# Attention kernel: ScalarE lays the transposed scores' mask, the transposed maximum moves to the bank of the sums, GpSimd adds the bias

## What was changed

Transposed scores (group t-1, two halves of four heads): the mask matmuls are left out. Instead ScalarE copies the transposed mask, `mask_n[:, 1]`, broadcast over four batch elements, to each of the four banks: for the first half (`lay_first`, N0 to N3 of ScalarE's list) at the end of the step before, and for the second half (`lay_second`, J0 to J3) in the middle of the step, each after VectorE has taken the row maxima from that bank. TensorE waits for all four. The very last group still gets its second mask by matmuls. The transposed maximum goes to part 1 of the bank `sum_ps`; the values of a group wait for it to have been read. The sums and the output projection start with `start=True` instead of adding to a cleared or biased bank, so VectorE's clearing and ScalarE's bias writes go, and GpSimd adds the bias to `o_sb` ahead of the statistics. In the lists TensorE's O3 moves ahead of V0, and ScalarE's take-outs O2, O3 move among the exponentials.

```diff
             def transpose_max(t):
                 pe.wait_ge(smax_twice, t + 1)
-                nc.tensor.transpose(sc_ps[0][:, 0, :], smax[:].rearrange("p i s j b -> p (i s j b)"),
-                                    identf[:]).then_inc(maxT_psum, 1)
+                nc.tensor.matmul(sum_ps[:, 1, :], smax[:].rearrange("p i s j b -> p (i s j b)"), identf[:], is_transpose=True,
+                                 start=False, stop=True, skip_group_check=True).then_inc(maxT_psum, 1)
-            def mask_scores_T(g, j, a):
-
-                if j == 0:
-                    pe.wait_ge(clo_ready, g + 1)
-                elif a:
-                    pe.wait_ge(smax_ready, UNITS * (g + 1) + HC)
+            def mask_scores_T(g, a):
+
+                if a:
+                    pe.wait_ge(laid_second, HC * (g + 1))
                 else:
                     pe.wait_ge(p_ready, UNITS * g + HC)
-                put_mask(mask_k)
+                    put_mask(mask_k)
             def scores_T(g, j):
...
+                if j == 0:
+                    pe.wait_ge(laid_first, HC * (g + 1))
...
+                if j == 0:
+                    pe.wait_ge(clo_ready, g + 1)
...
             def values(g, par, u):
...
+                if u == PAIR:
+                    pe.wait_ge(clo_ready, min(g + 2, STEPS))
...
-                    wait(pe, sum_cleared, g)
...
-                                          start=False, stop=True, skip_group_check=True)
+                                          start=(u == 0), stop=True, skip_group_check=True)
...
             def project_o(g, b):
...
-                pe.wait_ge(o_biased, G * g + b + 1)
+                if g >= STEPS - 2:
+                    pe.wait_ge(v_ready, 2 * STEPS)
+                    pe.wait_ge(o_ready, G * g + b - 1)
+                else:
+                    wait(pe, o_ready, G * g + b)
...
# TensorE
-            ORDER = ("Q0 Y0 Y1 Y2 Y3 N0 E0 Q1 R0 Q2 R1 K0 S0 O0 Q3 L0 O1 N1 E1 O2 L1 V0 O3 K1 S1 P0 P1 P2 P3 V1 "
+            ORDER = ("Q0 Y0 Y1 Y2 Y3 E0 Q1 R0 Q2 R1 K0 S0 O0 Q3 L0 O1 N1 E1 O2 L1 O3 V0 K1 S1 P0 P1 P2 P3 V1 "
                   "M0").split()
...
# ScalarE
+            def lay_first(t, i):
+
+                act.wait_ge(smax_ready, UNITS * t + HC + i + 1)
+                nc.scalar.activation(sc_ps[i][:], mask_n[:, 1].unsqueeze(1).to_broadcast([P, HC, N]),
+                                     ACT.Copy).then_inc(laid_first, 1)
...
-            def put_bias(g, b):
...
-                nc.scalar.activation(o_ps(g, b), bproj_sb[:], ACT.Copy, scale=OS * WS).then_inc(o_biased, 1)
...
-            ORDER = ("R0 Q0 R1 H0 R2 Y0 E0 E1 E2 Q1 E3 C0 B0 Q2 H1 R3 O0 H2 H3 B1 C1 Q3 O1 B2 E4 O2 E5 B3 E6 E7 "
-                  "L0 O3 V0 M0 A0 V1").split()
+            def lay_second(g, i):
+
+                act.wait_ge(smax_ready, UNITS * (g + 1) + i + 1)
+                nc.scalar.activation(sc_ps[i][:], mask_n[:, 1].unsqueeze(1).to_broadcast([P, HC, N]),
+                                     ACT.Copy).then_inc(laid_second, 1)
+            ORDER = ("R0 Q0 R1 H0 R2 Y0 E0 E1 E2 Q1 E3 C0 Q2 H1 R3 O0 H2 J0 H3 J1 C1 J2 Q3 J3 O1 E4 O2 E5 E6 "
+                  "O3 E7 L0 V0 N0 N1 N2 N3 M0 A0 V1").split()
...
# VectorE
-                nc.vector.memset(sum_ps[:, 0, :], 0.0).then_inc(sum_cleared, 1)
...
             def stats_o(g, b):
-                dve.wait_ge(o_ready, G * g + b + 1)
+                dve.wait_ge(o_biased, G * g + b + 1)
...
# GpSimd
+            def bias_o(g, b):
+                pool.wait_ge(o_ready, G * g + b + 1)
...
+                nc.gpsimd.tensor_tensor(o_sb[:, b], o_sb[:, b], bproj_sb[:], ALU.add).then_inc(o_biased, 1)
...
-            ORDER = ("C0 H0 H1 C1 H2 H3 C2 C3 X0 N0 W0 W1 W2 W3 K0 D0").split()
+            ORDER = ("C0 H0 H1 C1 A0 H2 H3 C2 C3 A1 A2 A3 X0 N0 W0 W1 W2 W3 K0 D0").split()
```

More of the change, by code:

```diff
@@ L195, in build @@
         o_biased = sem("o_biased")
-        sum_cleared = sem("sum_cleared")
+        laid_second = sem("laid_second")
         stats2 = sem("stats2")
@@ L209, in build @@
         pool_zero = sem("pool_zero")
+        laid_first = sem("laid_first")
         xg = x.rearrange("(g b) n d -> g n b d", b=G)
@@ L397, in transpose_max @@
                 pe.wait_ge(smax_twice, t + 1)
-                nc.tensor.transpose(sc_ps[0][:, 0, :], smax[:].rearrange("p i s j b -> p (i s j b)"),
-                                    identf[:]).then_inc(maxT_psum, 1)
-            def mask_scores_T(g, j, a):
-                if j == 0:
-                    pe.wait_ge(clo_ready, g + 1)
-                elif a:
-                    pe.wait_ge(smax_ready, UNITS * (g + 1) + HC)
+                nc.tensor.matmul(sum_ps[:, 1, :], smax[:].rearrange("p i s j b -> p (i s j b)"), identf[:], is_transpose=True,
[3 more added lines that the diff above has]
+                    pe.wait_ge(laid_second, HC * (g + 1))
                 else:
                     pe.wait_ge(p_ready, UNITS * g + HC)
-                put_mask(mask_k)
+                    put_mask(mask_k)
             def scores_T(g, j):
-                if g == 0 and j == 0:
-                    pe.wait_ge(pool_const, 6)
-                    pe.wait_ge(act_const, 3)
+                if j == 0:
+                    pe.wait_ge(laid_first, HC * (g + 1))
                 for b in range(G):
@@ L421, in scores_T @@
                                              start=False, stop=True, skip_group_check=True)
+                if j == 0:
+                    pe.wait_ge(clo_ready, g + 1)
+                if g == 0 and j == 0:
+                    pe.wait_ge(pool_const, 6)
+                    pe.wait_ge(act_const, 3)
+                for b in range(G):
                     for i in range(HC):
@@ L473, in project_o @@
                     for j in range(DC):
-                        mm = nc.tensor.matmul(o_ps(g, b), o[:, b, j], w[:, j], start=False, stop=True, skip_group_check=True)
+                        mm = nc.tensor.matmul(o_ps(g, b), o[:, b, j], w[:, j], start=(k == 0 and j == 0), stop=True,
+                                              skip_group_check=True)
                 mm.then_inc(o_psum, 1)
-            ORDER = ("Q0 Y0 Y1 Y2 Y3 N0 E0 Q1 R0 Q2 R1 K0 S0 O0 Q3 L0 O1 N1 E1 O2 L1 V0 O3 K1 S1 P0 P1 P2 P3 V1 "
+            ORDER = ("Q0 Y0 Y1 Y2 Y3 E0 Q1 R0 Q2 R1 K0 S0 O0 Q3 L0 O1 N1 E1 O2 L1 O3 V0 K1 S1 P0 P1 P2 P3 V1 "
                   "M0").split()
             FIRST = ("Q0 Q1 Q2 K0 S0 Q3 L0 L1 K1 S1 V0 V1 M0").split()
-            LAST = ("N0 Y0 Y1 Y2 Y3 E0 R0 N1 E1 O0 R1 O1 P0 P2 P1 P3 O2 Y0+ Y1+ Y2+ Y3+ O3 R0+ R1+ O0+ O1+ O2+ "
+            LAST = ("Y0 Y1 Y2 Y3 E0 R0 N1 E1 O0 R1 O1 P0 P2 P1 P3 O2 Y0+ Y1+ Y2+ Y3+ O3 R0+ R1+ O0+ O1+ O2+ "
                   "O3+").split()
@@ L498, in step @@
                 elif kind == "N" and e:
-                    mask_scores_T(t - 1, i, a)
+                    mask_scores_T(t - 1, a)
                 elif kind == "E" and e:
@@ L570, in max_high @@
                 wait(act, clo_ready, t)
-                nc.scalar.activation(cpart[:], sc_ps[0][:, 0, :], ACT.Copy, scale=max_flag[:, 0:1]).then_inc(chi_ready, 1)
+                nc.scalar.activation(cpart[:], sum_ps[:, 1, :], ACT.Copy, scale=max_flag[:, 0:1]).then_inc(chi_ready, 1)
+            def lay_first(t, i):
+                act.wait_ge(smax_ready, UNITS * t + HC + i + 1)
+                nc.scalar.activation(sc_ps[i][:], mask_n[:, 1].unsqueeze(1).to_broadcast([P, HC, N]),
+                                     ACT.Copy).then_inc(laid_first, 1)
             def exps(g, u):
@@ L597, in take_o @@
                 nc.scalar.activation(o_sb[:, b], o_ps(g, b), ACT.Copy, scale=1.0 / (OS * WS)).then_inc(o_ready, 1)
-            def put_bias(g, b):
[L600 to L606, removed]
-                nc.scalar.activation(o_ps(g, b), bproj_sb[:], ACT.Copy, scale=OS * WS).then_inc(o_biased, 1)
-            ORDER = ("R0 Q0 R1 H0 R2 Y0 E0 E1 E2 Q1 E3 C0 B0 Q2 H1 R3 O0 H2 H3 B1 C1 Q3 O1 B2 E4 O2 E5 B3 E6 E7 "
-                  "L0 O3 V0 M0 A0 V1").split()
-            FIRST = ("R0 R1 H0 H1 R2 R3 Q0 Q1 H2 H3 Q2 Q3 Z0 Z1 V0 V1 M0 L0").split()
-            LAST = ("Y0 E0 E1 E2 E3 C0 B0 B1 E4 E5 E6 E7 C1 O0 B2 O1 A0 B3 O2 Y0+ O3 B0+ B1+ C0+ C1+ O0+ B2+ "
-                  "O1+ B3+ O2+ O3+").split()
+            def lay_second(g, i):
[4 more added lines that the diff above has]
+                  "O3 E7 L0 V0 N0 N1 N2 N3 M0 A0 V1").split()
+            FIRST = ("R0 R1 H0 H1 R2 R3 Q0 Q1 H2 H3 Q2 Q3 Z0 Z1 V0 V1 N0 N1 N2 N3 M0 L0").split()
+            LAST = ("Y0 E0 E1 E2 E3 C0 E4 E5 E6 E7 C1 O0 O1 A0 O2 Y0+ O3 C0+ C1+ O0+ O1+ O2+ O3+").split()
             def step(t, kind, i, k, a, e, d, prep, norm, load):
@@ L625, in step @@
                     max_high(t)
+                elif kind == "N" and a:
+                    lay_first(t, i)
                 elif kind == "E" and e:
@@ L633, in step @@
                     take_o(t - 2, i)
-                elif kind == "B" and d:
-                    put_bias(t - 2, i)
```

(16 more changed lines are left out.)

## What the kernel has to compute

```python
h = jnp.maximum(_layernorm(x, axis=-1), 0.0)
x = x + _L0_gnn_ref(h, adj, adj, L0_gnn_b)        # max over features of relu(adj @ h + bias)
h = jnp.maximum(_layernorm(x, axis=-1), 0.0)
x = x + _L1_gnn_ref(h, w_qkv, w_proj, b_proj, ln_gamma, ln_beta, adj)

def _L1_gnn_ref(...):                              # 8 heads of 32
    q, k, v = x @ w_qkv
    attn = einsum('bhnd,bhmd->bhnm', q, k) * scale
    attn = where(attn_mask == 0, -inf, attn)       # attn_mask is adj
    attn = softmax(attn)
    o = einsum('bhnm,bhmd->bhnd', attn, v)
    o = o @ w_proj + b_proj
    return o + layernorm(o) * ln_gamma + ln_beta
```

## The kernel as it stood

| what | value |
|---|---|
| time, median of 3 runs (lowest to highest) | 735.55 us (735.25 to 737.12) |
| span of the profiled execution | 735.5 us |
| TensorE (PE) busy | 706.0 us, 96% |
| VectorE (DVE) busy | 613.1 us, 83% |
| ScalarE (ACT) busy | 505.3 us, 69% |
| GpSimd (POOL) busy | 400.5 us, 54% |
| PE busy in the stretch from 100 to 650 us | 550.00 of 550.00 us, granted clock 1.00 |
| PE in the stretch from 700 to 736 us | 16.73 of 36.00 us, granted clock 0.73 |
| second query projection of a step, start in two steps on end | 399.61 and 421.10 us |
| share of PE in the chain that ended last | 91% |

### One profiled run, no edit

One profiled execution on the slowest core, in us unless ns is written; L12 is line 12 of the kernel. 1 busy time (PEld: TensorE's weight loads), 2 busy tenths in 40 slices (PEclk: granted clock), 3 DMA queues, 4 the chain that ended last, 5 costly groups with the idle time before them and its releaser, 6 DMA issues.

```text
span 735.5 us, 37378 instructions
## 1 busy us (share of the span) xinstructions
PE 706.0 (96%) x16151; PEld 487.9 (66%) x16151; DVE 613.1 (83%) x1482; ACT 505.3 (69%) x1159; POOL 400.5 (54%) x723
## 2 busy tenths in 40 slices
PE   6999999999999999999999999999999999999972
PEld 3466766777666677776667777666777666777651
DVE  3668898889889888888988898898888889888746
ACT  3656777777687767768777676877767687765551
POOL 5415556556645645565565556556455555545346
PEclk9999999999999999999999999999999999999985
DMA  8432554444455344445534344554435455341222
GB/s 196 116 90 60 118 118 90 88 97 109 89 117 119 89 89 94 112 90 117 117 90 90 93 113 90 118 115 90 89 92 116 89 117 111 68 87 34 31 32 57
DMA packets 102819, 70.49 MB, mean 96 GB/s; under 512 B 68368, under 2 KB 101904, under 8 KB 102160
## 3 DMA queue, kind: packets, MB, share of 16 engines
q1 hardware_dynamic: 86288, 51.85, 27.1%
q0 software_dynamic: 16368, 16.25, 16.4%
HBM read 34.54 MB, written 33.03 MB: 92 GB/s over the span
## 4 chain that ended last, share of the span: by engine, by line
PE 91%; DVE 3%; ACT 2%; DMA 1%; issue 1%; POOL 1%; SPq 1%; DVEq 0%; POOLq 0%; ACTq 0%
PE a_ps L349 22%; PE sum_ps L474 12%; PE a_ps L361 11%; PE pv_ps L444 9%; PE sum_ps L447 8%; PE sc_ps L420 7%; PE sc_ps L392 7%; PE sc_ps L370 6%; PE a_ps L331 5%; PE pv_ps L459 2%; PE sc_ps L424 2%; DVE smax L698 1%; DMA x_sb<-in_x 1%; PE a_ps L474 1%; ACT p_sb L578 1%
## 5 line engine op out<-in xcount | busy, mean ns | idle before, releaser
L578 ACT ACTIVATE p_sb<-sc_ps 128x512 f32<-128x512 f32 x256 | 142.8, 603 | 35.7 <-PE sc_ps L424 35.7
L698 DVE TENSOR_REDUCE smax<-sc_ps 128x4 f32<-128x512 f32 x256 | 158.4, 681 | 1.9 <-PE sc_ps L392 1.8
L878 POOL TENSOR_TENSOR oT_lo<-oT,oT_hi 128x256 f16<-128x256 f32 x128 | 84.7, 673 | 97.3 <-ACT oT_hi L591 97.3
L349 PE MATMUL a_ps<-hT,w_hi 128*128 128x512 f16 x512 | 133.0, 383 | 2.3 <-DMA hT<-h_parts 2.1
L444 PE MATMUL pv_ps<-p_sb,v_sb 128*32 128x128 f32 x2048 | 105.5, 276 | 0.4 <-DVE oT L731 0.3
L447 PE MATMUL sum_ps<-p_sb,sel_sum 128*32 128x128 f32 x2048 | 104.4, 273 | 0.2 <-issue 0.2
L686 DVE TENSOR_TENSOR qk_lo<-a_ps,qk_hi 128x512 f16<-128x512 f32 x128 | 86.2, 674 | 18.2 <-ACT qk_hi L565 16.2
L872 POOL TENSOR_TENSOR h_parts<-h_sb,h_parts 128x256 f16<-128x256 f32 x128 | 84.6, 680 | 17.4 <-ACT h_parts L541 14.5
L571 ACT ACTIVATE cpart<-sc_ps,max_flag 128x128 f16<-128x128 f32 x32 | 11.7, 367 | 115.6 <-PE sc_ps L398 115.6
L915 POOL DMA_DIRECT2D out<-y_sb x31 | 41.8, 1347 | 76.4 <-DMA out<-in_x 69.6
L533 ACT ACTIVATE h_sb<-x_sb,shift,rstd 128x256 f32<-128x256 f32 x128 | 78.5, 615 | 6.9 <-POOL shift L865 6.9
(11 more groups left out here) (114 smaller groups left out, 1764.1 us busy)
## 6 DMA issues: line engine op xcount, KB each, us to landing
x_sb<-in_x SPq DMA_DIRECT2D x32, 512.0 KB, 4.0
out<-in_x SPq DMA_DIRECT2D x31, 512.0 KB, 3.6
out<-y_sb POOLq DMA_DIRECT2D x31, 512.0 KB, 5.9
w_sb<-in_L_gnn_w_qkv SPq DMA_DIRECT2D x1, 768.0 KB, 7.1
hT<-h_parts SPq DMA_TRANSPOSE x33, 6.0
out<-t_sb SPq DMA_DIRECT2D x2, 256.0 KB, 2.2
wp_sb<-in_L_gnn_w_proj SPq DMA_DIRECT2D x1, 256.0 KB, 5.2
gamma_sb<-in_L_gnn_ln_gamma SPq DMA_DIRECT2D x1, 128.0 KB, 6.1
```

Source lines behind the costliest of these rows:

```text
L349: mm = nc.tensor.matmul(a_ps[c % 2][:].rearrange("p (b n) -> p b n", b=G), w[:, dc, col:col + P], hT[:, par, part, :, dc], start=(k == 0), ...
L578: nc.scalar.activation(p_sb[:, j, i], sc_ps[i][:], ACT.Exp, scale=SCALE).then_inc(p_ready, 1)
L698: nc.vector.tensor_reduce(smax[:, i, 0, j], sc_ps[i][:], AX.X, ALU.max).then_inc(smax_ready, 1)
L878: nc.gpsimd.tensor_tensor(oT_lo[:, b], oT[:, b], oT_hi[:, b], ALU.subtract).then_inc(olo_ready, 1)
```

## A guess before measuring

TensorE was taken to bound the kernel, busy without a gap through 21.49 us steps. A 1.45 us wait less 0.72 us of removed matmuls adds 0.73 us a step, 21 us over 29 steps: 756 us, range 744 to 772.

## Timing with the edit

Change in run time: +5.9%.

The changed kernel takes 779.08 us (median of 4 runs, 778.33 to 779.75) against 735.6 us before: a ratio of 1.0587, with a 95% interval of 1.0572 to 1.0602. It is 43.5 us slower. The profiled execution took 777.2 us, against 735.5 us.

The account below looks back on a forecast made before the run.

Parts of the forecast that it names:

- The direction and the main cause: Slower, chance 0.85: in each step TensorE waits some 1.45 us for ScalarE's four second-half mask copies.
- What the change removes: On TensorE's list: two sets of mask matmuls, 0.36 us each, together 0.72 us a step.
- The wait: TensorE, ready for the second half's scores at about 407.25, waits until the fourth bank at 408.7: some 1.45 us a step.
- The walk: ScalarE's list from the take-out at 404.77 through the four mask copies (1.96 us) and the drain of the last: 3.95 us.
- The net per step: In each full step: 1.45 us wait less 0.72 us removed matmuls, 0.73 us more; 21 us over 29 steps.
- a lower clock: TensorE's matmuls might slow after each step's wait, as in the drain (up to twice as long); range reaches further up.
- The drain: At the kernel's end: loses its bias writes but gains GpSimd's adds, near zero.
- The other way named: Mask copies cost ScalarE only about 0.15 us or overlap TensorE's work: no wait, 713 us; faster given 0.11.

## Looking back

### Why the prediction had the main cause right and the time wrong

**The direction and the main cause were forecast.** The main cause of the measured outcome is that TensorE waits for the four mask copies in the middle of ScalarE's list: 1.54 us in each step, 47.3 us in the run. With the second half's mask put by matmuls again and all else of the change kept, the kernel took 744.15 us instead of 779.08, and most steps 21.21 us instead of 22.45. That other parts of the change lengthen every step (GpSimd's adds, the bank of the sums, the regrouped rows of the maximum, the first half's copies) is ruled out by that run.

**What the change removes was sized right.** By the forecast, two sets of mask matmuls at 0.36 us each were to come off TensorE's step. The first half shows it alone: from the transposition of the maximum to the second query projection it was 4.75 us before (416.35 to 421.10) and is 4.39 us after (395.67 to 400.06).

**The wait was a little larger than its term.** The prediction walked ScalarE's list from the take-out behind the output projection to the fourth copy, 3.95 us, and got a wait of 1.45 us. The walk took 4.05 us (405.22 to the copy's end at 409.27), and the profile shows a wait of 1.54 us. The copies cost 0.51 to 0.52 us from start to start, where 0.49 had been taken from the exponentials.

**The net per step was 0.96 us, not 0.73.** The profile's 1.54 us begin at the modelled end of the last matmul, while the prediction counted from where the next matmul could start. Counted its way, TensorE was ready 2.49 us after the start of the take-out (404.77 to 407.26 in the kernel before) and could go on 4.10 us after it (405.22 to 409.32), so the term of 1.45 us was 1.61. Less 0.72 for the two sets of mask matmuls and plus 0.08 between the third output projection and the maximum, that is 0.97; the steps show 0.96. From the first maximum to the last that makes 27.7 us, where 21 were forecast.

**The step that failed: nothing was reckoned for TensorE's instruction supply.** The sum took TensorE's list to cost its matmuls and its waits. But 11.0 us of the 41.6 between the two traces are in steps longer than the others, 10.3 of it in five that have a stall of 1.4 to 2.1 us, from start to start, put down to issue in the waits. Without these 11.0 us the time would have been some 768 us, by subtraction, and in the range. TensorE's instructions come in blocks of 256 by DMA. In the stalls a block of 3 to 5 us is followed by one whose packet started only 1.9 to 4.5 us after the border, with the 32 KB packets of the copy of x running just then. In the kernel before, a step has 1,023 instructions, close to four blocks, so the borders keep to places where this does no harm; the change took 65 away, and the borders drift into the transposed scores every fourth step. That this needs nothing of the change itself is shown by the kernel before with only its warm-up matmuls altered: 146 instructions more ahead of the loop, and it took 781.86 us; 256 more, and it took 736.1 us. That the copy delays the packet is shown in the shifted kernel, by issuing it later: 759.52 us, and the stalls fell from 41.4 to 15.5 us. In the changed kernel the copy was not moved alone. There its packets begin 1.7 to 2.1 us ahead of the late instruction packet at each of the five borders, but up to 2.4 us after the border itself, so that part of the delay stays open.

**The clock fell once, not in every step.** The prediction left room above for a lower clock after each wait. The granted clock stayed at 1.00 behind the waits of 1.54 us. It fell once in the steps, to half for 3.4 us, after the longest stall. The windows of the changed kernel (length, then busy time of each engine, then granted clock, DMA share, GB/s):

```profile
236.00:237.00 1.00, 1.00 (x66) 0.80 (x55) 1.00 (x3) 1.00 (x4) 0.00 (x0) 1.00 0.06 16
237.00:239.00 2.00, 0.18 (x14) 0.01 (x3) 1.47 (x4) 0.29 (x1) 1.34 (x1) 1.00 0.02 4
239.00:243.00 4.00, 3.90 (x27) 1.84 (x27) 0.68 (x2) 2.66 (x5) 0.00 (x0) 0.60 0.98 135
```

TensorE was busy for 0.18 of 2.00 us, and then ran at a mean of 0.60 for 4 us. That step took 26.26 us, and the next two with a stall 24.27 and 24.25. Of the 2.0 us more, 0.3 are the longer stall (2.13 against 1.81 us), and some 1.7 the fall, half of its 3.4 us; both are part of the 11.0.

**Two small terms were missing.** In the first step four mask copies stand ahead of the take-out of the maximum with nothing to hide behind: it starts 2.3 us later (35.19 against 32.88), though the transposition itself starts only 0.24 us later. The drain was forecast near zero and is 0.7 us longer.

**The rivals.** The other way named, a faster kernel with copies that cost 0.15 us or hide behind TensorE's work, did not come about: the copies cost 0.52 us each. But the way to less loss was in their place in the list. With the same copies in a row ahead of three other tasks the wait fell to 0.23 us; the kernel took 766.6 us, since TensorE then waited 0.69 us a step for `oT_lo`, GpSimd's part of the next output projection's input, and the stalls stayed.

### What to carry to other kernels

Work taken off the bounding engine and given to a half-idle one is judged by where it stands in the second engine's list: add up what lies between the event that releases that stretch and the last task the bounding engine needs, and compare with the time the bounding engine has for it. Where the bounding engine runs many short instructions, also watch its idle time put down to issue: number its instructions, and if the stalls come at one number past multiples of 256, an edit that adds or removes instructions can, as here, cost per cents that have nothing to do with what the edit does. A control that shifts the stream by a number of instructions ahead of the loop, and one that shifts it by 256, tells the two apart.

### What was not expected of the hardware

- The time of one and the same loop moved by 6% with the place of the instruction block borders: 781.86 us shifted by 146 instructions, 736.1 us shifted by 256, 735 to 739 us unshifted.
- A block of 256 instructions is one packet of 16 KB; in the kernel before it takes 0.9 to 1.4 us. In the shifted kernel's stalls TensorE went on 1.3 to 1.6 us after the packet's end, so a packet that lands just ahead of the border still leaves a stall; in the kernel before it lands 2.1 us ahead or more.
- The 16 KB packet starts later where large packets of another queue run: in the shifted kernel, beside 32 KB packets of an HBM to HBM copy, it started 1.5 to 2.4 us after the border, and 0.9 to 1.6 us after it with the copy issued later.
- Left open: why, with the copy out of the way, the packet still starts 0.9 to 1.6 us after the border in those places, and in the changed kernel with its stores on SyncE 1.2 to 3.3 us; and whether GpSimd's store adds to the stall at all. Moving that store to SyncE shortened the stalls, but moved the copy too; the store alone was not tried.
